# A local-attention decoder: values weighed straight into turned o, mask on VectorE, shift on GpSimd, normalisation by halves, a new order

### What does this kernel compute?

```python
for i in range(6):                                   # x: (4, 256, 128)
    q, k, v = split(shift_tokens(x) @ Wqkv[i])       # 16 heads of 64
    q, k = rotary(l2norm(q) * qs), rotary(l2norm(k) * ksc)
    sim = einsum('bhwie,bhwje->bhwij', bq, bk2) * 8
    sim = where(mask, -max, sim)                     # windows of 32 x 64
    out = einsum('bhwij,bhwje->bhwie', softmax(sim), bv2)
    x = out @ Wo[i] + x
    h = layernorm(shift_tokens(x)) * g + b
    a, gate = split(h @ W1[i] + b1[i])               # 2 x 341
    x = (a * gelu(gate)) @ W2[i] + b2[i] + x
```

### Which lines change?

- Mask: the two products per half are gone; scores are written as they are, and VectorE adds a mask kept in SBUF while it moves them into `probs` (`add_mask`). The maximum is then read from `probs`, and the shift by it is done there by GpSimd.
- Sum: the column of ones is gone. VectorE sums the exponentials (`totals`) and takes the reciprocal, GpSimd multiplies `probs` with it (`share`), before TensorE turns them.
- Weighing: the values are now the weights (64x64) and the turned probabilities the moving side (32 columns), so the product comes out as features by tokens, two heads over the partitions. The 16 transposes of `o`, `evacuate` and `turn_o` are gone; ScalarE copies the banks straight to `o_t`.
- The 13 small VectorE instructions of the reciprocal root of the squared norms are done once for q and once for k (26 of half the width).
- Scores and weighing are each issued in quarters with other work between them, the loads of weights are in another order, and every engine's list is another one. The last layer norm uses the front banks.

```diff
-            def scores(s, half):
-                ...
-                for par in range(2):
-                    rows = slice(64 * par, 64 * par + 64)
-                    mm(PS[par][:, :], mask_rows[rows, :], mask_q[rows, :], start=True, stop=False, skip_group_check=True)
-                for j in range(GH):
+            def scores(s, quarter):
+                half, part = divmod(quarter, 2)
+                ...
+                for j in range(2 * part, 2 * part + 2):
...
-                                          start=False, stop=(j == GH - 1 and side == 1 and u == 3), skip_group_check=True)
+                                          start=True, stop=True, skip_group_check=True)
...
-            def weigh(s, g):
-                ...
-                for j in range(GH):
-                    h = 2 * (GH * half + j) + par
-                    for side in range(2):
-                        r = 64 * side
-                        for u in range(4):
-                            keys = (v_late, v)[u % 2][r:r + 64, batch(s) % 2, u // 2, h * VW:(h + 1) * VW]
-                            last = mm(PO[32 * u:32 * u + 32, side, j * VW:(j + 1) * VW],
-                                      probs_t[r:r + 64, g * GH + j, 32 * u:32 * u + 32], keys,
-                                      start=True, stop=True, skip_group_check=True)
-            def turn_o(s, n):
-                ...
-                for j in range(4):
-                    c = half * 4 + j
-                    last = nc.tensor.transpose(bank[:, j * P:(j + 1) * P], o[:, side, c * P:(c + 1) * P], ident[:, :])
+            def weigh(s, quarter):
+                half, part = divmod(quarter, 2)
+                ...
+                for j in range(2 * part, 2 * part + 2):
+                    for u in range(4):
+                        for side in range(2):
+                            r = 64 * side
+                            late = u % 2 == 0 and (side, u) != (0, 0)
+                            c = j * P + u * WIN
+                            for par in range(2):
+                                h = 2 * (GH * half + j) + par
+                                values = (v_late if late else v)[r:r + 64, batch(s) % 2, u // 2, h * DH:(h + 1) * DH]
+                                last = mm(PO[64 * par:64 * par + 64, side, c:c + WIN], values,
+                                          probs_t[r:r + 64, (2 * half + par) * GH + j, 32 * u:32 * u + 32],
+                                          start=True, stop=True, skip_group_check=True)
...
-            def lowest(s, k):
-                nc.vector.tensor_reduce(negm[:, k, :, :], blocks(PS[par]), AX.X, ALU.max, negate=True).then_inc(s_negm, 1)
-            def shift(s, k):
-                ...
-                tt(probs_of(k), blocks(PS[k % 2]), negm[:, k, :, :].unsqueeze(3).broadcast_to([P, GH, 2, KW]),
-                   ALU.add).then_inc(s_shifted, 1)
-            def evacuate(s, g):
-                ...
-                nc.vector.reciprocal(rsum[:, :, g, :], src[:, :, :, DH]).then_inc(s_rsum, 1)
-                ...
-                tt(dst, src[:, :, :, 0:DH], rsum[:, :, g, :].unsqueeze(3).broadcast_to([P, 2, GH, DH]), ALU.mult).then_inc(s_o, 1)
+            def add_mask(s, k):
+                ...
+                tt(probs_of(k), blocks(PS[par]), mask[:, :, :].unsqueeze(1).broadcast_to([P, GH, 2, KW]),
+                   ALU.add).then_inc(s_masked, 1)
+            def lowest(s, k):
+                dve.wait_ge(s_masked, at(4, s, k))
+                nc.vector.tensor_reduce(negm[:, k, :, :], probs_of(k), AX.X, ALU.max, negate=True).then_inc(s_negm, 1)
+            def totals(s, k):
+                dve.wait_ge(s_probs, at(NG, s, k))
+                nc.vector.tensor_reduce(total[:, k, :, :], probs_of(k), AX.X, ALU.add).then_inc(s_total, 1)
+                dve.wait_ge(s_total, at(NG, s, k))
+                nc.vector.reciprocal(rsum[:, k, :, :], total[:, k, :, :]).then_inc(s_rsum, 1)
...
-            def norm_step(s, k):
-                y, z, mh, tmp = rnorm[:, :, :], ssq_c[:, :, :], minus_half_ssq[:, :, :], rn_tmp[:, :, :]
+            def norm_step(s, half, k):
+                heads = lambda ap: ap.rearrange("p t (w f h) -> p t w f h", w=2, f=2)[:, :, :, half, :]
+                total, y, z, mh, tmp = (heads(ap[:, :, :]) for ap in (ssq, rnorm, ssq_c, minus_half_ssq, rn_tmp))
...
+            def shift(s, k):
+                pool.wait_ge(s_negm, at(4, s, k))
+                pr = probs_of(k)
+                tt(pr, pr, negm[:, k, :, :].unsqueeze(3).broadcast_to([P, GH, 2, KW]), ALU.add).then_inc(s_shifted, 1)
+            def share(s, k):
+                pool.wait_ge(s_rsum, at(NG, s, k))
+                pr = probs_of(k)
+                tt(pr, pr, rsum[:, k, :, :].unsqueeze(3).broadcast_to([P, GH, 2, KW]), ALU.mult).then_inc(s_share, 1)
```

GpSimd's list of a step after the change (the lag behind i is the second argument after the piece; `shift` and `share` are new in it):

```diff
             def step(i):
+                go(shift, i, 3, 2)
+                go(shift, i, 3, 3)
+                go(normalise, i, 2, 2)
+                go(share, i, 3, 2)
                 go(normalise, i, 2, 3)
                 go(combine, i, 2, 7)
+                go(share, i, 3, 3)
...
+                go(shift, i, 2, 0)
                 go(combine, i, 1, 3)
+                go(shift, i, 2, 1)
                 go(combine, i, 1, 4)
-                go(root, i, 3)
-                finish(final_root, i, 4)
                 go(combine, i, 1, 5)
+                go(share, i, 2, 0)
                 go(combine, i, 1, 6)
                 go(normalise, i, 1, 0)
                 go(normalise, i, 1, 1)
-                go(normalise, i, 1, 2)
+                go(share, i, 2, 1)
+                go(root, i, 3)
+                finish(final_root, i, 4)
```

More of the change, by code:

```diff
@@ L8 @@
 F32 = mybir.dt.float32
-BF16 = mybir.dt.bfloat16
 ALU = mybir.AluOpType
@@ L40, in build @@
     with ctx:
-        ctx.enter_context(nc.allow_low_precision(reason="the mask added to the scores is bf16"))
         def sb(name, shape, dt=F32):
@@ L63, in build @@
         rot = sb("rot", [P, 2, NT, 4 * DH])
-        mask_q = sb("mask_q", [P, CH], BF16)
+        mask = sb("mask", [P, 2, KW])
         minus_half = sb("minus_half", [P, 8])
@@ L182, in finish, with finish_now @@
         def finish(stage, i, lag):
+            first = PASSES - B
+            if i - lag - 1 == first:
+                stage(first)
+            if first < i - lag < PASSES:
+                stage(i - lag)
+        def finish_now(stage, i, lag):
             if PASSES - B <= i - lag < PASSES:
@@ L214, in bank_of, with final_bank @@
             return ps[[u[3] for u in USES if u[:2] == (name, n)][0]]
-        def used(name, p):
-            return live(p) and (name != "final" or p >= PASSES - B)
+        def final_bank(s):
+            return PF[batch(s) % 2]
         def last_use(name, k, s):
@@ L226, in last_use @@
                     p = s + lag - USES[i][2] - back
[L227 removed]
+                    if USES[i][3] == bank and live(p):
                         return USES[i][0], USES[i][1], p
[L229 removed]
+                if back and USES[j][3] == bank and live(s - back):
                     return name, k, s - back
@@ L242, in build @@
         soft_t = probs_t[:, :, :].rearrange("p h q -> p (h q)").rearrange("p (b n) -> p b n", n=2 * N)
-        w_e = [o[:, 0, i * P:(i + 1) * P] for i in range(8)]
+        w_e = [entry_w[:, i, :] for i in range(8)]
         WQ, WK, WV, WOT, XQ, XK, XV, SAME = range(8)
-        vb1, vb2 = o[:, 1, 0:P], o[:, 1, P:2 * P]
+        vb1, vb2 = entry_w[:, 8, :], entry_w[:, 9, :]
         ctx_t, x_nb = flat(o_t)[:, 0:T], flat(o_t)[:, T:2 * T]
@@ L292, in entry_loads @@
             load(ident[:, :], a["ident"], e_xq)
-            load(mask_rows[:, :], a["mask_rows"], s_const)
-            load(mask_q[:, :], a["mask_q"], s_const)
+            load(mask[:, :, :], a["mask"], s_const)
             load(rot_base[:, :, :], a["rot_base"], s_const)
@@ L681, in next_feed, with next_contract @@
                     sp.wait_ge(s_c2, at(1, s, 0))
+                    sp.wait_ge(s_g01, at(1, s, 0))
                     load(layer_of(s) + 1, "w1")
+            def next_contract(s):
+                if batch(s) == B - 1 and has_next(s):
                     sp.wait_ge(s_hid, at(1, s, 0))
@@ L687, in next_feed, with next_bias @@
                     load(layer_of(s) + 1, "w2")
+            def next_bias(s):
+                if batch(s) == B - 1 and has_next(s):
                     sp.wait_ge(s_x2, at(1, s, 0))
@@ L777, in turn @@
                 last.then_inc(s_turn, 1)
-            def scores(s, half):
-                pe.wait_ge(s_qkt, at(8, s, 4 * half + 3))
-                free_bank("scores", half, s)
-                for par in range(2):
-                    rows = slice(64 * par, 64 * par + 64)
-                    mm(PS[par][:, :], mask_rows[rows, :], mask_q[rows, :], start=True, stop=False, skip_group_check=True)
-                for j in range(GH):
+            def scores(s, quarter):
+                half, part = divmod(quarter, 2)
```

(106 more changed lines are left out.)

228 lines of the change are left out of this document (101 added, 127 removed).

### What did one profiled run look like?

The page is one execution under the profiler, slowest core; times in us unless marked ns, Lnnn a source line. Parts: engine busy times, 40 slices in busy tenths (PEclk is TensorE's granted clock), DMA queues, the critical chain, the costliest instruction groups (busy, mean ns, idle before and its releaser), DMA issues.

```text
span 941.8 us, 36495 instructions
## 1 busy us (share of the span) xinstructions
PE 882.1 (94%) x15804; PEld 617.7 (66%) x15804; DVE 761.0 (81%) x1558; ACT 564.8 (60%) x1033; POOL 470.0 (50%) x440
## 2 busy tenths in 40 slices
PE   8767899999999999999999999999999999999985
PEld 5632466676666677676677777666667766766764
DVE  4465888988988989898888898898898898888542
ACT  3223557667667667666666765765665766755642
POOL 0146547546536546645635744743744754662400
PEclk9787999999999999999999999999999999999997
DMA  5101102301202201212201211210211210210100
GB/s 164 52 0 41 42 3 70 87 3 42 66 25 71 87 3 42 80 30 62 76 15 31 80 53 48 65 42 25 65 42 47 65 42 25 66 42 3 48 9 11
DMA packets 27327, 44.07 MB, mean 47 GB/s; under 512 B 4480, under 2 KB 15936, under 8 KB 27168
## 3 DMA queue, kind: packets, MB, share of 16 engines
q1 hardware_dynamic: 26480, 41.49, 15.5%
q10 hardware_dynamic: 688, 0.25, 0.1%
HBM read 18.84 MB, written 0.52 MB: 21 GB/s over the span
## 4 chain that ended last, share of the span: by engine, by line
PE 81%; issue 4%; DVE 4%; POOL 1%; ACT 0%; POOLq 0%; DVEq 0%
PE front L768 24%; PE front L775 9%; PE back L851 9%; PE weighed L827 8%; PE scores L796 7%; PE back L879 6%; PE front L808 5%; PE back L838 4%; PE back L931 3%; PE back L858 2%; PE scores L785 2%; PE back L872 1%; PE back L864 1%; POOL rope L1337 1%; DVE rope_b L1149 1%
## 5 line engine op out<-in xcount | busy, mean ns | idle before, releaser
L1329 POOL TENSOR_TENSOR rope<-rope,rope_b 128x512 f32<-128x512 f32 x192 | 242.2, 1272 | 159.9 <-DVE rope_b L1149 159.9
L768 PE MATMUL front<-wqkv,xk 128*128 128x512 f32 x576 | 298.6, 616 | 9.8 <-DVE rope_b L1149 8.2
L1337 POOL TENSOR_TENSOR rope<-rope,rnorm 128x512 f32<-128x512 f32 x192 | 196.2, 1043 | 45.0 <-DVE rnorm L1172 45.0
L996 ACT ACTIVATE sq<-front 128x512 f32<-128x512 f32 x192 | 114.9, 599 | 123.0 <-PE front L768 120.5
L1013 ACT COPY qk_t<-front 128x512 f32<-128x512 f32 x192 | 111.1, 592 | 96.9 <-PE front L775 96.9
L1145 DVE TENSOR_TENSOR rope<-front,rot 128x512 f32<-128x512 f32 x192 | 131.8, 686 | 42.4 <-ACT sq L996 36.3
L1126 DVE TENSOR_REDUCE ssq<-sq 128x8 f32<-128x512 f32 x192 | 127.9, 677 | 4.7 <-ACT sq L996 4.4
L1149 DVE TENSOR_TENSOR rope_b<-front,rot 128x512 f32<-128x512 f32 x192 | 130.6, 680 | 0.0
L768 PEld LDWEIGHTS front<-wqkv,xk 128*128 128x128 f32 x576 | 94.1, 193 | 54.6 <-issue 23.4
L775 PE MATMUL front<-ident,rope 128*128 128x128 f32 x768 | 114.1, 276 | 6.1 <-DVE rope_b L1149 5.2
L1350 POOL TENSOR_TENSOR rstd<-var,minus_half 128x2 f32<-128x2 f32 x24 | 17.0, 706 | 200.2 <-DVE var L1211 200.2
(11 more groups left out here) (213 smaller groups left out, 1295.9 us busy)
## 6 DMA issues: line engine op xcount, KB each, us to landing
v_late<-v SPq DMA_DIRECT2D x48, 390.0 KB, 3.7
wqkv<-in_wqkv SPq DMA_DIRECT2D x36, 256.0 KB, 2.8
v_late<-v SPq DMA_DIRECT2D x24, 130.0 KB, 3.6
wo<-in_wo SPq DMA_DIRECT2D x6, 512.0 KB, 3.9
w<-in_w SPq DMA_DIRECT2D x6, 341.0 KB, 2.9
w<-in_w SPq DMA_DIRECT2D x6, 192.0 KB, 2.5
qk_scale<-in_qk_scale SPq DMA_DIRECT2D x6, 128.0 KB, 4.3
o_t<-in_x_nb SPq DMA_DIRECT2D x2, 256.0 KB, 4.1
```

Of the source, the lines that this page charges most:

```text
L768: mm(bank[:, :], xk[:, b, t * P:(t + 1) * P], wqkv[:, c * CH:(c + 1) * CH], start=True, stop=True).then_inc(s_proj, 1)
L996: fn(sq[:, n % 4, :], bank_of("project", n)[:, :], ACT.Square).then_inc(s_sq, 1)
L1329: tt(ch, ch, rope_b[:, n % 4, :], ALU.add).then_inc(s_radd, 1)
L1337: tt(ch3, ch3, rnorm[:, t, c * HC:(c + 1) * HC].unsqueeze(2).broadcast_to([P, HC, DH]), ALU.mult).then_inc(s_rope, 1)
```

### What were the times without the change?

| what | value |
| --- | --- |
| median time of 3 runs | 940.99 us (940.7 to 945.64) |
| profiled execution, its own time / its span | 943.64 us / 941.8 us |
| busy TensorE (PE) / VectorE (DVE) | 882.1 us (94%) / 761.0 us (81%) |
| busy ScalarE (ACT) / GpSimd (POOL) | 564.8 us (60%) / 470.0 us (50%) |
| chain that ended last: PE / issue / DVE | 81% / 4% / 4% |
| one step: starts of the layer norm's product (L1218) in two steps in a row | 420.52 us, 455.44 us |
| weighing in the stretch 75 to 400 us: PE busy, instructions | 31.30 us, 2240 |
| the first product with the reciprocal root in a step (L1172), at 417.64 and at 452.57 us | 1.21 us each; the later ones of a step 0.22 to 0.23 us |

### What was predicted before the run?

TensorE bounded the kernel before; VectorE was to set the pace after, at 33.9 us a step. A gain of 1.0 us x 24 = 24 us gave 941 - 24 = 917 us, range 880 to 955 us.

### Faster or slower?

The kernel now needs 4.4% more time.

The kernel became slower: 983.5 us (982.28 to 986.78, 4 runs) against 942.46 us in the same comparison, ratio 1.0437, 95% interval 1.0406 to 1.0468.

A forecast was written before the change was run, and what follows sets the result against it.

The forecast's parts named there:

- That TensorE is relieved: TensorE, 34.2 us a step, loses the transposes of o, 2.3 us a pass, and the mask products, 0.8 us.
- the allowance: Weighing on TensorE: about the same time as before, with up to 1 us a pass more if wider weights cost.
- the 31 to 32 of the prediction: TensorE's need in us a step after the change, down from 34.2.
- the better end that the prediction named: If norm-step waits stay as now, a step falls to 32.5 us and the time to about 883 us.
- VectorE's eight full pieces are exchanged for eight like ones: Softmax on VectorE: eight full-width pieces are replaced by eight similar ones.
- VectorE would take over the pace: VectorE, at 32.5 to 34.5 us a step, sets the pace instead of TensorE; 33.9 us taken.
- its norm steps wait for GpSimd: VectorE norm steps with both operands in SBUF seem to wait: means 512 and 367 ns, against 0.22 us alone.
- The step that failed: Norm-step loss on VectorE may be 3 to 5 us, with twice the instructions and GpSimd busy 27 us a step.
- the 1.5 lost before: In the kernel before, VectorE's norm steps lose about 1.5 us a pass, seemingly waiting for GpSimd.
- the thirteen more instructions cost next to nothing by themselves: Norm steps on VectorE double in number at half the width; spread between other work, each costs little by itself.
- The strongest way to the other side: Norm steps wait nearly every time and the softmax chain adds waits: 35.7 us a step, 960 us; slower had chance 0.26.
- the filling: Filling and emptying of the pipeline were left as they are in the forecast time.

The follow-up runs named there:

- the run without waits: Changed kernel with its 26 norm steps a pass replaced by VectorE reductions reading one operand in SBUF, rnorm a copy of the squared norms: 902.45 us, ratio 0.9568.
- the run with less GpSimd work: Changed kernel without GpSimd's eight new pieces a pass (shift and division by the sum left out, exponent scaled by 0.05): 923.54 us, ratio 0.9797.

### Why was the prediction wrong?

Forecast were 917 us (880 to 955) and a faster kernel; it took 983.5 us, 4.4% more.

The main cause of the outcome: VectorE's small norm steps (the instructions of the reciprocal root) are held until the GpSimd instruction beside them ends, 254 of the 624 in the changed kernel. With each of them replaced by a reduction of the same 32 elements a partition that reads one operand in SBUF (the root itself is left out), and everything else of the change kept, the kernel took 902.5 us: 81 us less than the change, 40 less than the kernel before. The change doubled these steps from 13 to 26 a pass, spread them over the whole step of the pipeline and gave GpSimd eight more instructions of 1.04 us a pass. Norm steps longer than 0.3 us rose from 44 in the whole run to those 254, and each of them ends within 0.1 us of the end of a GpSimd instruction.

Point by point:

- That TensorE is relieved was right in direction. It lost the transposes of o and the mask products, 3.1 us a pass. The wider weighing gave back 1.0 us (17.8 instead of 13.8 ns an instruction; 40.85 / 2304 = 17.7 also in the run without waits), the top of the allowance. The scores, now in quarters, gave back another 0.4 us: 31.73 / 2368 = 13.4 ns in the run without waits, where they took 11.8. TensorE, when it alone sets the pace, needs 33.1 us a step and not the 31 to 32 of the prediction. These terms make 34.2 - 3.1 + 1.0 + 0.4 = 32.5; the remaining 0.6 us stay open. So the better end that the prediction named, 883 us, was out of reach even without any wait: that run took 902.5.
- That VectorE's eight full pieces are exchanged for eight like ones was right: together with the four maxima and the four reciprocals, which stay, they took 217.0 us before and 214.8 after.
- That VectorE would take over the pace, and that its norm steps wait for GpSimd, was right as a mechanism. The step that failed is the size of the term: 3 to 5 us of waits a pass, VectorE at 32.5 to 34.5 us a step. The norm steps took 11.8 us a pass, of which 4.6 remain without waits: 7.2 us of waits. In VectorE's busy time, where overlapping records count once, they are 6.4 us: 35.65 us a step, at 99% busy, against 29.26 in the run without waits. The rest of the sum held: 30.8 less the 1.5 lost before is 29.3 as well, so the thirteen more instructions cost next to nothing by themselves, as foretold.
- Why it was sized too low: I took the loss of before, 1.5 us for nine instructions with two operands in SBUF, and raised it by number and load. But before, all norm steps of a pass ran within 6.4 us, during half of which GpSimd stood idle; two of the thirteen were held. The change spreads the 26 over 33 us, nearly the whole step, where GpSimd is busy 75% of the time; ten to eleven are held. Number and load alone don't hold that many: with the steps halved in their old place 44 of them lasted over 0.3 us in the whole run, as before, and with more GpSimd work as well 111; in the new order there were 183 with GpSimd about as busy as before and 254 with its new pieces. And the four kinds with one operand (TENSOR_SCALAR), which took 188 to 196 ns before, at a place where GpSimd was idle, were held too: 366 to 525 ns for three of them. The prediction counted only the others.
- The strongest way to the other side, waits nearly every time and 35.7 us a step, is near to what happened, though not nearly every norm step was held but four in ten; the step measured as there is 36.05 us. Its time of 960 us fell short for two reasons. The first pass reached its layer norm 8.1 us later, where the prediction had left the filling as it was. And it reckoned from a single step of 34.92 us, while the steps of the kernel before take 34.56 on average (33.7 to 36.2): between the first and the last layer norm the change cost 30.7 us and not (35.7 - 34.92) x 24 = 19.
- A second error of method, shown in the kernel before: with each norm step split in two and nothing else changed it took 968.6 us, 25 us more, though VectorE was 88% busy and no more steps were held: a second full hold had moved ahead of the shift that the exponential waits for. Averages of busy time don't price a hold that stands on the way to the exponential.

By kind of instruction, in the changed kernel: steps with two operands in SBUF (`TENSOR_TENSOR`, `SCALAR_TENSOR_TENSOR`) have means of 373 to 661 ns, the `TENSOR_SCALAR` ones up to 525, and the same places filled with reductions 171 to 182 ns. Not every `TENSOR_SCALAR` step is held: 22 of L1166 lie wholly inside GpSimd's root (L1368, 128x2, 0.71 us) and take 0.17 us. It is VectorE that stands still: the median of GpSimd's products is 1.04 to 1.05 us in all eight traces.

What stays open: how the 41 us divide between the doubled number, the busier GpSimd and the new order; the counts are of held steps and not of time. No run has the new order with undivided norms, and none has the kernel before without its own waits. Adding GpSimd work to the kernel before (1014.8 us) lengthened GpSimd's own chain, and taking its new pieces out of the changed kernel (923.5 us) also shortened the softmax. Nor does a run show why a norm step is held where a reduction of the same size is not.

### What carries over to other kernels?

Before work is moved to GpSimd, list VectorE's small instructions of the kinds that were held here: those with two operands in SBUF (in the changed kernel 0.17 us became up to 1.26) and TENSOR_SCALAR on SBUF (up to 1.31). Keep them few, wide, and in a block during which GpSimd is idle, rather than split and spread: in their old place 44 were held in the whole run, split or not, in the new order 254, and 183 without GpSimd's new pieces. Or give them a form that was not held: all 624 reductions stayed at 189 ns or less. When an engine's busy time is near the span, look whether its small instructions last longer than they did, since being held is counted as being busy: here 6.4 of the 35.65 us a step.

### What did the runs show that was not expected?

- The same instruction of 128x32 elements took from 172 to 1,182 ns. For one of the norm steps, an integer TENSOR_SCALAR, the mean was higher in the run with less GpSimd work (920 against 525 ns): the fixed lists decide which GpSimd instruction it meets.
- Splitting each norm step of the kernel before in two left the number of held ones at 44 and still cost 25 us; the new order, with GpSimd about as busy as before, had 183.
- Eight spare GpSimd products of 1.05 us a pass, which nothing reads, cost the kernel before 72 us (3.0 us a pass), with GpSimd 72% busy.
- The weighing's products with 64x64 weights and 32 moving columns took 17.8 ns an instruction, those with 64x32 weights and 65 columns 13.8: half the moving columns did not pay for the doubled tile.
